# The max pass of a four-layer graph network: spreading destinations and segment marks with TensorE instead of a broadcast transfer

## The chip, the cores and the metric

The kernel runs on one core of one Trainium2 chip. The metric is the device time of one execution in microseconds, the median of several runs. A profile is one execution taken by the hardware profiler. Each engine has its own instruction queue: PE (TensorE), DVE (VectorE), ACT (ScalarE), POOL (GpSimd) and SP (SyncE, which issues transfers); they meet only through semaphores.

## The reference, cut to what matters

Four graph layers run one after the other on 6250 nodes of 128 features and 100,000 edges sorted by destination. The change touches only the third, whose messages are reduced by a maximum:

```python
def _L2_gnn_ref(h, w, src, dst, W1, b1, W2, b2, U1, c1, U2, c2):
    n = h.shape[0]
    msg_in = jnp.concatenate([h[src], h[dst], w[:, None]], axis=1)
    msg = jax.nn.relu(msg_in @ W1 + b1) @ W2 + b2
    agg = jax.ops.segment_max(msg, dst, num_segments=n)
    deg = jax.ops.segment_sum(jnp.ones((dst.shape[0],), jnp.int32), dst, num_segments=n)
    agg = jnp.where((deg > 0)[:, None], agg, jnp.zeros((), h.dtype))
    upd_in = jnp.concatenate([h, agg], axis=1)
    return jax.nn.relu(upd_in @ U1 + c1) @ U2 + c2
```

The layer before it, called the mix layer here, also gathers one row for each edge, and adds the messages up by destination.

## The kernel before

The edges lie in 832 slots of 128 edges, each slot belonging to one block of 128 nodes. The max pass works on four slots at a time (GROUP = 4), in 208 steps (QUADS); its loops turn over RING = 16 slots, that is QPL = 4 steps, and the gathered rows are kept eight steps deep (DEEP = 2). The order on each engine is written out by hand: `max_step(it, q)` stands once for each engine and puts different stages of different steps T side by side, and the semaphores hold credit, so that an engine may run ahead.

In step T the engines do this:

- **POOL** (L616 to L622) issues four indirect transfers (L621). Each gathers 128 rows of the table `tab2` (the source's part of W1) for the 128 edges of a slot. A buffer is free again when PE has signalled `mm_done` for the step eight earlier.
- **SP** (`load_rows`, L475 to L482) issues two transfers a step, four steps deep: `rows_d` (for each edge its destination within the block, and a mark that is `FAR` = -10000 where a new segment begins) is broadcast to all 128 partitions of `rowbc`, 2 x 512 bf16 values in each, 256 KB; and `w_d`, nine rows with the edge weights split into bf16 parts, goes to `w9`, 9 KB. Both wait until the scan that read the buffer is done (`run_ready`).
- **PE** (`max_step`, L1731 to L1770) has four groups of matmuls. A, for step T: one matmul of `c9` by `w9` (L1740, the edge weight's share of W1), then for each slot one identity matmul that adds the gathered rows, transposed (L1746), and three that add the destination's share through the transposed one-hot `selT` (L1748); the last signals `mm_done`. B, for T-1: W2 by the hidden values (L1755). C, for T-3: four matmuls of the running maximum by the one-hot of last edges (L1762). D, for T-2: four transposes of the scan's result (L1769), which wait for the scan.
- **DVE** (`max_step`, L1134 to L1152): the scan of T-2 (L1145), a running maximum along the edges that the marks restart, with the marks in `rowbc` and the messages in PSUM bank 2; the transposed one-hots `selT` of T+1 (L1119), 512 destinations compared with the partition's number; the one-hot of T-2 (L795), in which the numbers 0 to 127 stand in PSUM bank 7 (`iota_ps`) and the last edges `dlLT` in SBUF; then the four adds of T-3 (L805).
- **ACT**: the hidden values of T (L1396, relu), the messages of T-2 with their bias from PSUM bank 3 to bank 2 (L1401), and the copy of D's transposes to `runT` (L1406).

The mix layer gathers with L575 and builds its one-hots with the same L795, there with `iota` and `dlT` both in SBUF; SP loads no rows for it.

Of the kernel before, what the change touches and what calls it, by code (L numbers as in the profile page):

```python
# [25 lines left out]
D = 128  # L26
# [52 lines left out]
SLOT_DMAS = 11  # L79
L1, L2 = 0, 1  # L80
# [52 lines left out]
def gnn(nc, io, out):  # L133
# [5 lines left out]
    with ctx:  # L139
# [17 lines left out]
        rows_d = dram("rows_d", [2, SPAD, P], bf16)  # L157
        w_d = dram("w_d", [9, SPAD, P], bf16)
# [28 lines left out]
        c9 = sb("c9", [9, D], bf16)  # L187
# [71 lines left out]
        rows_in = [sem(f"rows_in{q}") for q in range(QPL)]  # L259
# [147 lines left out]
        iota_ps = ps[:, 7, 0:P]  # L407
        run = part(3, half, 4, 2).rearrange("p (t n) -> p t n", t=2)
        runT = part(4, 0, 0, 1).rearrange("p (g n) -> p g n", g=GROUP)
        rowbc = part(4, 0, 1, QPL).bitcast(bf16).rearrange("p (q c n) -> p q c n", q=QPL, c=2)  # L410
        w9 = part(4, 0, 1 + QPL, QPL // 2).bitcast(bf16).rearrange("p (q n) -> p q n", q=QPL)
# [34 lines left out]
        def _(sp):  # L446
# [93 lines left out]
            with sp.Fori(0, LOOPS) as i:  # L540
                for q in range(QPL):
                    load_rows(i, q)
            load_rows(LOOPS, 0)
# [21 lines left out]
        def _(pool):  # L565
# [20 lines left out]
            for k in range(3):  # L586
                pool.dma_start(c9[3 * k:3 * k + 3, :], c_d[:, :]).then_inc(c_moved, 16)
# [5 lines left out]
            for j in range(SJ):  # L593
                if j:
                    pool.wait_ge(slot_turned, j)
                    pool.wait_ge(st_slots, 16 * SLOT_DMAS * j)
                pool.indirect_dma_start(got.rearrange("p c e -> p (c e)"), None, io["edges"].rearrange("t c e -> t (c e)"),
                                        bass.IndirectOffsetOnAxis(tsi[:, j:j + 1], 0)).then_inc(ld_slots, 16)
                pool.indirect_dma_start(got_w, None, io["weights"],
                                        bass.IndirectOffsetOnAxis(tsi[:, j:j + 1], 0)).then_inc(ld_slots, 16)  # L600
                pool.wait_ge(slot_rows, j + 1)
                for c in range(2):
                    pool.dma_start(rows_d[c].rearrange("(j q) e -> j q e", q=P)[j], rr[:, c, :]).then_inc(st_slots, 16)
                for k in range(9):
                    pool.dma_start(w_d[k].rearrange("(j q) e -> j q e", q=P)[j], wpart[:, k // 3, :]).then_inc(st_slots, 16)
# [43 lines left out]
        def _(dve):  # L649
# [135 lines left out]
            for s_, n_ in ((mm_done, CREDIT), (acc_done, CREDIT), (run_ready, QPL), (hid_out, QPL),  # L785
                           (msg_done, QPL), (msg_out, QPL), (runT_done, QPL), (runT_out, QPL), (maxed, QPL), (evacuated, BANKS)):
                dve.sem_inc(s_, n_)
# [81 lines left out]
            dve.wait_ge(ld_misc, 80)  # L869
            for k in range(PARTS):  # L870
# [243 lines left out]
            def transposed_one_hots(it, q):  # L1114
# [3 lines left out]
                dve.wait_ge(rows_in[q % QPL], (it + (q // QPL)) * 32 + 32)  # L1118
                dve.tensor_scalar(selT[:, q % 2, :], rowbc[:, q % QPL, 0, :], slot_id[:, 0:1], None, ALU.is_equal).then_inc(st_ready, 1)  # L1119
# [11 lines left out]
            link(dve.tensor_copy(iota_ps, iota))  # L1131
            transposed_one_hots(0, 0)

            def max_step(it, q):  # L1134
                at = LOOPS if isinstance(it, str) else it
                T = at * QPL + q
                if stages_of(it, q, 2):
# [5 lines left out]
                    dve.wait_ge(run_ready, T + (QPL - 2))  # L1143
                    before = LOW if (isinstance(it, int) and q == 2) else run[:, (q - 3) % 2, GROUP * P - 1:GROUP * P]
                    dve.tensor_tensor_scan(run[:, (q - 2) % 2, :], rowbc[:, (q - 2) % QPL, 1, :], ps[:, 2, :], before, ALU.add, ALU.max).then_inc(run_ready, 1)  # L1145
                if not isinstance(it, str):
                    transposed_one_hots(at, q + 1)
                if stages_of(it, q, 2):

                    one_hots(dlLT, q, at * RING + (q - 2) * GROUP, iota_ps).then_inc(sel_ready, 1)  # L1150
# [92 lines left out]
        def _(act):  # L1243
# [145 lines left out]
            def max_step(it, q):  # L1389
# [7 lines left out]
                if stages_of(it, q, 1):  # L1397
# [3 lines left out]
                    act.activation(ps[:, 2, :], ps[:, 3, :], ACT.Identity, bias=col("b2")).then_inc(msg_out, 1)  # L1401
# [64 lines left out]
        def _(pe):  # L1466
# [263 lines left out]

            def max_step(it, q, deep=0, h=0):  # L1731
                at = LOOPS if isinstance(it, str) else it
                T = at * QPL + q
                if not isinstance(it, str):
# [5 lines left out]
                    pe.matmul(ps[:, q % 2, :], c9[:, :], w9[0:9, q, :], start=True, stop=False, skip_group_check=True)  # L1740
# [9 lines left out]
                    last.then_inc(mm_done, GROUP)  # L1750
                if stages_of(it, q, 1):
# [12 lines left out]
                if stages_of(it, q, 2):  # L1764
# [5 lines left out]
                    last.then_inc(runT_done, 1)  # L1770

            for h in range(DEEP):
# [150 lines left out]
```

## Time and profile before

| | us |
|---|---|
| median of three runs (5269.18 to 5272.5) | 5269.76 |
| the profiled execution, its span | 5771.7 |
| the same execution: PE busy | 4992.4 |
| PE weight loads busy | 3586.0 |
| DVE busy | 3660.0 |
| ACT busy | 2739.6 |
| POOL busy | 1847.7 |

The profiled execution is 501.9 us longer than the median. In the profile the mix layer's gathers start between 2263 and 3548 us and the max pass's between 3658 and 4936 us. A row of the timeline shows the start, the duration, the engine, the line, the operation with what it writes and reads, and in brackets how long the engine had been idle before it and what released it. "issue" stands for idle time in which the engine waited for nothing that the profile shows, "remote" for a releaser that the profile cannot name.

### The profile page before, as it was taken

To read this page: it belongs to the slowest core of one execution; us is meant where nothing else is said; L and a number is where in the kernel's file an instruction comes from. 1 tells how busy PE (TensorE), PEld (TensorE's weight loads), DVE (VectorE), ACT (ScalarE), POOL (GpSimd) and SP (SyncE) were. 2 spreads that over 40 slices of the span, in tenths; PEclk is the share of its full clock that TensorE was granted. 3 is DMA by queue.
4 is the path that set the end of the run, shared out by engine and by line. 5 is a ranking of instruction groups with operands and counts; after the bars stand their busy time and mean duration, and the time that the engine had idled before them with its cause. 6 is when DMAs were issued, how large, how long until landed. Compare 5 with 4: busy or idle time off the path is not lost.

```text
span 5771.7 us, 104492 instructions
## 1 busy us (share of the span) xinstructions
PE 4992.4 (86%) x27719; PEld 3586.0 (62%) x27720; DVE 3660.0 (63%) x9507; ACT 2739.6 (47%) x7037; POOL 1847.7 (32%) x1948
## 2 busy tenths in 40 slices
PE   5888879999999997888888888688888888899998
PEld 3444447888888885444444444566666566677775
DVE  7999994443433444666666667555555555588886
ACT  4777771111111114766677667322222222488884
POOL 0000001100000002666666665566666666111111
PEclk9999999999999998888889888799999999999999
DMA  4554556555555552111112111233333333233330
GB/s 97 161 159 157 160 160 220 197 188 179 191 185 199 194 187 72 45 45 45 45 45 46 44 45 43 79 88 86 86 88 86 87 87 86 78 115 137 137 125 28
DMA packets 388581, 650.09 MB, mean 113 GB/s; under 512 B 91140, under 2 KB 329694, under 8 KB 363179
## 3 DMA queue, kind: packets, MB, share of 16 engines
q1 hardware_dynamic: 330844, 526.22, 27.4%
q0 software_dynamic: 57424, 120.01, 8.4%
q8 instruction: 157, 2.57, 0.2%
q14 instruction: 156, 1.28, 0.1%
HBM read 511.57 MB, written 134.42 MB: 112 GB/s over the span
## 4 chain that ended last, share of the span: by engine, by line
PE 55%; another core or an unknown queue 13%; DVE 9%; issue 9%; ACT 6%; SPq 3%; DMA 3%; DVEq 2%; POOL 1%; ACTq 0%; POOLq 0%
PE ps L1634 21%; PE ps L1691 14%; PE ps L1829 8%; SPq L501 3%; PE ps L1598 2%; DMA A_d<-scaled 2%; PE ps L1690 2%; PE ps L1519 2%; ACT ps L1401 1%; ACT scaled L1294 1%; DVE rg L928 1%; ACT planes L1406 1%; DVE planes L1047 1%; DVE onehot L795 1%
## 5 line engine op out<-in xcount | busy, mean ns | idle before, releaser
L575 POOL DMA_INDIRECT rg<-tab_L,idxT x832 | 811.8, 976 | 1499.5 <-DMA tab_L<-planes 1025.9
L1634 PE MATMUL ps<-planes 128*128 128x384 bf16 (+1 forms) x7350 | 1224.6, 327 | 20.0 <-DVE planes L941 16.6
L1634 PEld LDWEIGHTS ps<-planes 128*128 128x128 f16 (+1 forms) x7350 | 1036.8, 142 | 172.2 <-issue 22.3
L1354 ACT ACTIVATE scaled<-onehot,rg 128x128 f32<-128x128 f32 x2912 | 893.2, 388 | 397.9 <-PE ps L1691 230.8
L1691 PE MATMUL ps<-scaled,rg 128*128 128x512 f32 x1664 | 1032.2, 714 | 0.0
L1690 PEld LDWEIGHTS ps<-rg,onehot 128*128 128x128 f32 x1664 | 342.7, 215 | 747.9 <-issue 401.7
L1294 ACT ACTIVATE scaled<-ps 128x392 f16 x1184 | 547.9, 499 | 209.9 <-DMA A_d<-scaled 133.4
L805 DVE TENSOR_TENSOR planes<-planes,ps 128x128 f32 x832 | 239.5, 288 | 570.0 <-remote 473.2
L928 DVE TENSOR_SCALAR rg<-onehot,planes 128x392 f16<-128x392 f16 x2368 | 580.1, 320 | 16.5 <-PE ps L1598 11.7
L1598 PE MATMUL ps<-rg 128*128 128x392 f16 x2368 | 562.6, 362 | 25.4 <-DVE rg L928 5.0
L1047 DVE TENSOR_TENSOR planes<-planes,ps 128x512 f32 x832 | 571.8, 687 | 16.0 <-issue 13.0
L1396 ACT ACTIVATE planes<-ps,cols 128x512 f32<-128x512 f32 x208 | 143.0, 687 | 912.8 <-remote 883.3
L1437 ACT ACTIVATE scaled<-ps,att 128x256 f32<-128x256 f32 x1225 | 504.1, 499 | 113.3 <-DVE dlLT L1211 38.6
L1313 ACT ACTIVATE rg<-rg 128x128 bf16<-128x128 f32 (+1 forms) x150 | 46.4, 309 | 1059.6 <-DVE rg L992 1059.6
L621 POOL DMA_INDIRECT rg<-tab_L,idxT x416 | 398.6, 958 | 281.7 <-remote 145.2
L621 POOL DMA_INDIRECT planes<-tab_L,idxT x416 | 393.4, 946 | 244.1 <-remote 146.0
L1690 PE MATMUL ps<-rg,onehot 128*128 128x5 f32 x1664 | 272.0, 234 | 221.8 <-ACT scaled L1354 64.7
L988 DVE COPY rg<-ps 128x128 f32<-128x128 f32 (+1 forms) x150 | 44.2, 295 | 574.2 <-PE ps L1634 574.2
L1045 DVE TENSOR_TENSOR planes<-planes,ps 128x5 f32 x832 | 133.9, 161 | 388.5 <-PE ps L1691 223.1
L1598 PEld LDWEIGHTS ps<-rg 128*128 128x128 f16 x2368 | 246.0, 155 | 139.7 <-issue 38.7
L1594 PE MATMUL ps<-onehot 128*128 128x1 f16 x1184 | 202.4, 171 | 112.7 <-ACT scaled L1294 83.8
L1145 DVE TENSOR_TENSOR_SCAN planes<-planes,ps 128x512 f32<-128x512 bf16 x208 | 266.1, 1279 | 52.3 <-ACT ps L1401 31.6
(282 smaller groups left out, 7790.5 us busy)
## 6 DMA issues: line engine op xcount, KB each, us to landing
planes<-A_d SPq DMA_DIRECT2D x196, 1568.0 KB, 8.4
A_d<-scaled SPq DMA_DIRECT2D x1184, 98.0 KB, 1.7
planes<-rows_d SPq DMA_DIRECT2D x209, 256.0 KB
rg<-tab_L,idxT POOLq DMA_INDIRECT x1248
planes<-tab_L,idxT POOLq DMA_INDIRECT x416
real_row<-real_d SPq DMA_DIRECT2D x200, 32.0 KB, 5.0
planes<-w_d SPq DMA_DIRECT2D x209, 9.0 KB
tab_L<-planes SPq DMA_DIRECT2D x7, 476.0 KB, 3.1
```

What stands on the lines that cost most here:

```text
L575: pool.indirect_dma_start(ring[:, q * GROUP + g, 0:width], None, table[:, :], bass.IndirectOffsetOnAxis(idxT[:, at:at + 1], 0)).then_inc(g ...
L621: pool.indirect_dma_start(max_rows[q * GROUP + g], None, tab2[:, :], bass.IndirectOffsetOnAxis(idxT[:, at:at + 1], 0)).then_inc(max_rows_i ...
L928: last = dve.tensor_scalar(key_hot[:, s % HOTS, h, :], key_row, colT[:, 0, h, s:s + 1], None, ALU.is_equal)
L1047: dve.tensor_tensor(at, at, ps[:, 2 * (s % 4), :].rearrange("p (m n) -> p m n", n=P), ALU.add).then_inc(acc_done, 1)
L1294: act.activation(strips[:, b, :], flat[:, bass.ds(banks[b], KEYS)], ACT.Copy).then_inc(evacuated, 1)
L1354: last = act.activation(scaled[:, s % 4, m * P:(m + 1) * P], onehot[:, q % 2, g, :], ACT.Copy, scale=ring[:, s, D + m:D + m + 1])
L1437: last = act.activation(gate[:, t % 4, :, :, j], ps_adv(q).rearrange("p (i n) -> p i n", i=2), ACT.Sigmoid, bias=att[:, 2 * k + j, 0:1])
L1598: last = pe.matmul(flat[:, bass.ds(banks[2 * b + 1], KEYS)], src_hot[:, s // HOTS % 2, :, k * HOTS + s % HOTS], key_hot[:, s % HOTS, k, :] ...
L1634: last = pe.matmul(ps_agg(u), a_blk[n % ABUF][:, 0:w, k], q_rows[l % 2][:, k].rearrange("p t n -> p (t n)"), start=(k == 0), stop=(k == BL ...
L1690: pe.matmul(ps[:, 2 * (s % 4) + 1, 0:MIX + 1], onehot[:, q % 2, g, :], ring[:, s, D:D + MIX + 1], start=True, stop=True)
L1691: pe.matmul(ps[:, 2 * (s % 4), :], ring[:, s, 0:D], scaled[:, s % 4, :], start=True, stop=True).then_inc(mm_done, 1)
L1829: last = pe.matmul(ps_pair(q), rows_view(3)[:, 2 * k + j, :], weight[t % 3][:, :, :, j].rearrange("p i n -> p (i n)"), start=(k == 0 and j ...
```

## The change

`rows_d` and its broadcast go. `w_d` gets two more rows for each edge, the marks (row 9) and the destinations (row 10), so SP issues one transfer of 11 rows a step, now eight buffers deep (RDEEP), and a buffer is free when its marks have been spread (`marks_spread`). `c9` becomes `c11` with zeros in rows 9 and 10, so that L1740 takes no notice of them. PE gets two matmuls a step with a selector `row_of` (11 rows, one of which is all ones) that copies one row to all 128 partitions: `spread_dl`, behind group A, writes the destinations of step T+1 to PSUM bank 7, and a second, at the end of the step, writes the marks of T-1 to bank 2. DVE then reads the destinations and the marks from PSUM; ACT writes the messages to SBUF (`msgs`) in place of bank 2; the numbers of the one-hot are read from SBUF (`iota`), since bank 7 is taken.

```diff
-        iota_ps = ps[:, 7, 0:P]
+        marks_ps, dl_ps = ps[:, 2, :], ps[:, 7, :]
...
-            def load_rows(it, q):
-                sp.wait_ge(run_ready, it * QPL + q + 1)
-                s0 = it * RING + q * GROUP
-                sp.dma_start(rowbc[:, q], rows_d[:, bass.ds(s0, GROUP), :].rearrange("(o c) g e -> o c (g e)", o=1).broadcast_to([P, 2, GROUP * P])
-                             ).then_inc(rows_in[q], 16)
-                sp.dma_start(w9[0:9, q, :], w_d[:, bass.ds(s0, GROUP), :].rearrange("k g e -> k (g e)")).then_inc(rows_in[q], 16)
+            def load_rows(it, r):
+                sp.wait_ge(marks_spread, it * RDEEP + r + 1)
+                sp.dma_start(rows11[0:ROWS11, r, :], w_d[:, bass.ds((it * RDEEP + r) * GROUP, GROUP), :].rearrange("k g e -> k (g e)")
+                             ).then_inc(rows_in[r], 16)
...
-                    pool.dma_start(rows_d[c].rearrange("(j q) e -> j q e", q=P)[j], rr[:, c, :]).then_inc(st_slots, 16)
-                for k in range(9):
+                    pool.dma_start(w_d[(AT_DL, AT_MARK)[c]].rearrange("(j q) e -> j q e", q=P)[j], rr[:, c, :]).then_inc(st_slots, 16)
+                for k in range(ROWS9):
...
-            def one_hots(dl, t, first_slot, numbers=iota):
-                a = numbers.rearrange("p (o n) -> p o n", o=1).broadcast_to([P, GROUP, P])
+            def one_hots(dl, t, first_slot):
+                a = iota.rearrange("p (o n) -> p o n", o=1).broadcast_to([P, GROUP, P])
...
+            dve.memset(c11[:, :], 0.0)
+            for k, at in enumerate((AT_MARK, AT_DL)):
+                dve.tensor_copy(row_of[:, k, :], ident[0:ROWS11, at:at + 1].broadcast_to([ROWS11, D]))
...
-                dve.wait_ge(rows_in[q % QPL], (it + (q // QPL)) * 32 + 32)
-                dve.tensor_scalar(selT[:, q % 2, :], rowbc[:, q % QPL, 0, :], slot_id[:, 0:1], None, ALU.is_equal).then_inc(st_ready, 1)
+                dve.wait_ge(dl_spread, it * QPL + q + 1)
+                dve.tensor_scalar(selT[:, q % 2, :], dl_ps, slot_id[:, 0:1], None, ALU.is_equal).then_inc(st_ready, 1)
...
-            link(dve.tensor_copy(iota_ps, iota))
...
+                    dve.wait_ge(marks_spread, T + (RDEEP - 1))
-                    dve.tensor_tensor_scan(run[:, (q - 2) % 2, :], rowbc[:, (q - 2) % QPL, 1, :], ps[:, 2, :], before, ALU.add, ALU.max).then_inc(run_ready, 1)
+                    dve.tensor_tensor_scan(run[:, (q - 2) % 2, :], marks_ps, msgs, before, ALU.add, ALU.max).then_inc(run_ready, 1)
...
-                    act.activation(ps[:, 2, :], ps[:, 3, :], ACT.Identity, bias=col("b2")).then_inc(msg_out, 1)
+                    act.activation(msgs, ps[:, 3, :], ACT.Identity, bias=col("b2")).then_inc(msg_out, 1)
...
+            def spread_dl(deep, r):
+                pe.wait_ge(rows_in[r % RDEEP], (deep + r // RDEEP) * 16 + 16)
+                pe.matmul(dl_ps, row_of[:, 1, :], rows11[0:ROWS11, r % RDEEP, :], start=True, stop=True).then_inc(dl_spread, 1)
...
-                    pe.matmul(ps[:, q % 2, :], c9[:, :], w9[0:9, q, :], start=True, stop=False, skip_group_check=True)
+                    pe.matmul(ps[:, q % 2, :], c11[:, :], rows11[0:ROWS11, h * QPL + q, :], start=True, stop=False, skip_group_check=True)
...
+                    spread_dl(deep, h * QPL + q + 1)
...
+                if stages_of(it, q, 1):
+                    pe.wait_ge(run_ready, T + (QPL - 1))
+                    r = QUADS - 1 if isinstance(it, str) else h * QPL + q - 1
+                    pe.matmul(marks_ps, row_of[:, 0, :], rows11[0:ROWS11, r % RDEEP, :], start=True, stop=True).then_inc(marks_spread, 1)
```

Where the new instructions stand is seen best on PE. In the loop of the max pass before, this follows the last matmul of group A (each row: line, instruction, what it writes and reads, and the semaphores that it waits for):

```order
L1753 REGISTER_ALU
L1755 MATMUL ps<-planes,matB 128x512 [waits msg_out,hid_out]
L1758 REGISTER_ALU
L1759 REGISTER_ALU [waits runT_out]
L1760 REGISTER_ALU [waits sel_ready]
L1762 MATMUL ps<-onehot,planes 128x128 [waits acc_done]
L1762 MATMUL ps<-onehot,planes 128x128 x3
L1769 MATMUL ps<-cst,planes 128x128 [waits runT_out,run_ready]
L1769 MATMUL ps<-cst,planes 128x128 x3
L435 ISA
L435 TENSOR_LOAD blk
L1740 MATMUL ps<-planes,c 128x512 [waits hid_out,st_ready,max_rows_in1]
```

The same place on PE after (the lines have moved by 12 or 13):

```order
L1740 ISA
L1741 MATMUL ps<-planes,row_of 128x512 [waits rows_in1]
L1766 REGISTER_ALU
L1768 MATMUL ps<-planes,matB 128x512 [waits msg_out,hid_out]
L1771 REGISTER_ALU
L1772 REGISTER_ALU [waits runT_out]
L1773 REGISTER_ALU [waits sel_ready]
L1775 MATMUL ps<-onehot,planes 128x128 [waits acc_done]
L1775 MATMUL ps<-onehot,planes 128x128 x3
L1782 MATMUL ps<-cst,planes 128x128 [waits runT_out,run_ready]
L1782 MATMUL ps<-cst,planes 128x128 x3
L1788 MATMUL ps<-planes,row_of 128x512 [waits run_ready]
```

L1741 has come between groups A and B, and L1788 between group D and the load of the next block numbers.

On DVE, one step of the loop before, from the scan to the first wait of the adds:

```order
L1139 REGISTER_ALU
L1145 SCALAR_TENSOR_TENSOR planes<-planes,ps 128x512 [waits run_ready,runT_done,msg_out]
L1117 REGISTER_ALU
L1119 TENSOR_SCALAR planes<-planes,slot_id 128x512 [waits rows_in2,mm_done]
L795 ISA
L795 TENSOR_TENSOR onehot<-ps,dlLT 128x512
L435 REGISTER_ALU
L435 TENSOR_LOAD blk
L803 REGISTER_ALU [waits maxed]
```

The same step on DVE after:

```order
L1144 REGISTER_ALU
L1150 REGISTER_ALU [waits run_ready,runT_done,msg_out]
L1152 SCALAR_TENSOR_TENSOR planes<-ps,planes 128x512 [waits marks_spread]
L1123 REGISTER_ALU
L1125 TENSOR_SCALAR planes<-ps,slot_id 128x512 [waits dl_spread,mm_done]
L798 ISA
L798 TENSOR_TENSOR onehot<-cst,dlLT 128x512
L440 REGISTER_ALU
L440 TENSOR_LOAD blk
L806 REGISTER_ALU [waits maxed]
```

Nothing has changed places on DVE; the three instructions read from other memories (`planes` is SBUF, `ps` PSUM, `cst` SBUF), and two of the waits are for PE's spreads.

## Rows read from the trace of the kernel before

**Rows 1.** The page: span, and the DMA issues of the broadcast.

```profile
span 5771.7 us, 104492 instructions
...
planes<-rows_d SPq DMA_DIRECT2D x209, 256.0 KB
```

**Rows 2.** Gathers by line: count, duration min/median/max in ns, first and last start.

```profile
L575 POOL DMA_INDIRECT rg<-tab_L,idxT x832: 942/947/4547, 2263.1 to 3547.6; - x167
...
L621 POOL DMA_INDIRECT planes<-tab_L,idxT x416: 942/947/957, 3683.5 to 4935.8; - x139
```

**Rows 3.** Timeline of one max step: start us, duration us, engine, line, idle before.

```profile
4300.88 0.38 PE L1740 MATMUL ps<-planes,c 9*128 9x512 bf16 x1
...
4306.98 0.38 PE L1740 MATMUL ps<-planes,c 9*128 9x512 bf16 x1
4307.23 0.95 POOL L621 DMA_INDIRECT rg<-tab_L,idxT  x1 [0.30 <-issue]
...
4309.23 0.19 PEld L1746 LDWEIGHTS ps<-cst,rg 128*128 128x128 f32 x1 [1.22 <-issue]
...
4309.37 0.69 ACT L1396 ACTIVATE planes<-ps,cols 128x512 f32<-128x512 f32 x1 [4.38 <-remote]
...
4309.61 0.95 POOL L621 DMA_INDIRECT rg<-tab_L,idxT  x1 [1.43 <-remote]
...
4309.69 1.55 DVE L805 TENSOR_TENSOR planes<-planes,ps 128x128 f32 x4 [2.54 <-remote]
```

**Rows 4.** Timeline from the last gather on: the steps left over.

```profile
4935.84 0.95 POOL L621 DMA_INDIRECT planes<-tab_L,idxT  x1 [0.30 <-issue]
...
4949.43 0.33 DVE L1119 TENSOR_SCALAR planes<-planes,slot_id 128x512 bf16<-128x512 bf16 x1
...
4949.68 0.37 SPq L480 DMA_DIRECT2D planes<-rows_d  x1
...
4950.82 0.09 PEld L1740 LDWEIGHTS ps<-planes,c 9*128 9x128 bf16 x1 [0.17 <-issue]
4950.82 0.38 PE L1740 MATMUL ps<-planes,c 9*128 9x512 bf16 x1
...
4951.14 0.49 PE L1746 MATMUL ps<-cst,planes 128*128 128x128 f32 x2
...
4955.30 0.38 PE L1740 MATMUL ps<-planes,c 9*128 9x512 bf16 x1
```

**Rows 5.** Busy us of PE, PEld, DVE, ACT, POOL by stretch; granted clock; DMA share.

```profile
2275.00:3565.00 1290.00, 1082.58 (x3327) 555.73 (x3327) 872.22 (x2289) 892.37 (x2908) 801.71 (x826) 0.88 0.19 45
3700.00:4900.00 1200.00, 966.22 (x6733) 719.72 (x6734) 618.30 (x1343) 338.50 (x578) 736.48 (x779) 0.98 0.32 86
```

**Rows 6.** DVE and ACT instructions by line, columns as in rows 2.

```profile
L1119 DVE TENSOR_SCALAR planes<-planes,slot_id x209: 326/328/570, 3680.2 to 4967.0; 128x512 bf16<-128x512 bf16 x105
...
L795 DVE TENSOR_TENSOR onehot<-cst,dlT x209: 628/684/752, 2266.1 to 3559.8; 128x512 f32<-128x512 f32 x105
L795 DVE TENSOR_TENSOR onehot<-ps,dlLT x208: 665/683/687, 3705.9 to 4974.6; 128x512 f32<-128x512 f32 x104
...
L1396 ACT ACTIVATE planes<-ps,cols x208: 682/687/699, 3685.1 to 4966.6; 128x512 f32<-128x512 f32 x104
...
L1401 ACT ACTIVATE ps<-ps,cols x208: 652/654/665, 3703.8 to 4971.5; 128x512 f32<-128x512 f32 x104
```

**Rows 7.** Gathers, 2300 to 3500 and 3900 to 4700 us: busy us, mean ns, idle before.

```profile
L575 POOL DMA_INDIRECT rg<-tab_L,idxT x776 | 754.4, 972 | 446.0 <-issue 212.6 <-PE ps L1691 153.8 <-remote 79.6
...
L621 POOL DMA_INDIRECT rg<-tab_L,idxT x262 | 247.8, 946 | 156.5 <-remote 96.6 <-issue 59.9
```

**Rows 8.** Timelines of DVE and POOL: a one-hot and a gather that starts inside it.

```profile
2318.15 0.68 DVE L795 TENSOR_TENSOR onehot<-cst,dlT 128x512 f32<-128x512 f32 x1
...
2318.21 1.45 POOL L575 DMA_INDIRECT rg<-tab_L,idxT  x1 [0.31 <-issue]
...
3776.74 0.68 DVE L795 TENSOR_TENSOR onehot<-ps,dlLT 128x512 f32<-128x512 f32 x1
...
3777.00 0.95 POOL L621 DMA_INDIRECT rg<-tab_L,idxT  x1 [0.31 <-issue]
```

More of the change, by code:

```diff
@@ L79 @@
 SLOT_DMAS = 11
+ROWS9 = 9
+ROWS11 = ROWS9 + 2
+AT_MARK, AT_DL = ROWS9, ROWS9 + 1
+RDEEP = 2 * (RING // GROUP)
 L1, L2 = 0, 1
@@ L156, in gnn @@
         blk_d = dram("blk_d", [SPAD], i32)
-        rows_d = dram("rows_d", [2, SPAD, P], bf16)
-        w_d = dram("w_d", [9, SPAD, P], bf16)
+        w_d = dram("w_d", [ROWS11, SPAD, P], bf16)
         c_d = dram("c_d", [3, D], bf16)
@@ L186, in gnn @@
         pick = sb("pick", [PARTS * MIX, MIX, P])
-        c9 = sb("c9", [9, D], bf16)
+        c11 = sb("c11", [ROWS11, D], bf16)
+        row_of = sb("row_of", [ROWS11, 2, D], bf16)
         bn = sb("bn", [P, 2 * CHUNKS, 6])
@@ L258, in gnn @@
         sig_ready = sem("sig_ready")
-        rows_in = [sem(f"rows_in{q}") for q in range(QPL)]
+        rows_in = [sem(f"rows_in{q}") for q in range(RDEEP)]
+        dl_spread, marks_spread = sem("dl_spread"), sem("marks_spread")
         st_ready = sem("st_ready")
@@ L406, in gnn @@
         hidT = part(3, half, 1, 2).rearrange("p (t n) -> p t n", t=2)
-        iota_ps = ps[:, 7, 0:P]
+        marks_ps, dl_ps = ps[:, 2, :], ps[:, 7, :]
         run = part(3, half, 4, 2).rearrange("p (t n) -> p t n", t=2)
         runT = part(4, 0, 0, 1).rearrange("p (g n) -> p g n", g=GROUP)
-        rowbc = part(4, 0, 1, QPL).bitcast(bf16).rearrange("p (q c n) -> p q c n", q=QPL, c=2)
-        w9 = part(4, 0, 1 + QPL, QPL // 2).bitcast(bf16).rearrange("p (q n) -> p q n", q=QPL)
+        rows11 = part(4, 0, 1, RDEEP // 2).bitcast(bf16).rearrange("p (q n) -> p q n", q=RDEEP)
+        msgs = part(4, 0, 1 + RDEEP // 2, 1)
         far = pl[:, 4, (1 + QPL + QPL // 2) * 512:(1 + QPL + QPL // 2) * 512 + (DEEP - 1) * RING * D].rearrange("p (r w) -> p r w", w=D)
@@ L539, in _ @@
             sp.wait_ge(st_slots, 16 * SLOT_DMAS * SJ)
[L540 to L543, printed above, removed]
+            with sp.Fori(0, QUADS // RDEEP) as i:
+                for r in range(RDEEP):
+                    load_rows(i, r)
+            load_rows(QUADS // RDEEP, 0)
             sp.wait_ge(unlooped, LAYERS * VB)
@@ L586, in _ @@
             for k in range(3):
-                pool.dma_start(c9[3 * k:3 * k + 3, :], c_d[:, :]).then_inc(c_moved, 16)
+                pool.dma_start(c11[3 * k:3 * k + 3, :], c_d[:, :]).then_inc(c_moved, 16)
             pool.wait_ge(c_moved, 48)
@@ L785, in _ @@
             for s_, n_ in ((mm_done, CREDIT), (acc_done, CREDIT), (run_ready, QPL), (hid_out, QPL),
-                           (msg_done, QPL), (msg_out, QPL), (runT_done, QPL), (runT_out, QPL), (maxed, QPL), (evacuated, BANKS)):
+                           (msg_done, QPL), (msg_out, QPL), (runT_done, QPL), (runT_out, QPL), (maxed, QPL), (marks_spread, RDEEP), (evacuated, BANKS)):
                 dve.sem_inc(s_, n_)
@@ L1148, in max_step @@
                 if stages_of(it, q, 2):
-                    one_hots(dlLT, q, at * RING + (q - 2) * GROUP, iota_ps).then_inc(sel_ready, 1)
+                    one_hots(dlLT, q, at * RING + (q - 2) * GROUP).then_inc(sel_ready, 1)
                 if stages_of(it, q, 3):
@@ L1770, in max_step @@
                     last.then_inc(runT_done, 1)
+                if stages_of(it, q, 1):
+                    pe.wait_ge(run_ready, T + (QPL - 1))
+                    r = QUADS - 1 if isinstance(it, str) else h * QPL + q - 1
+                    pe.matmul(marks_ps, row_of[:, 0, :], rows11[0:ROWS11, r % RDEEP, :], start=True, stop=True).then_inc(marks_spread, 1)
+            spread_dl(0, 0)
             for h in range(DEEP):
```

## The prediction

> **What bounds the kernel now.** I read the page's first line and its DMA issues first, then the two gather lines, then one max step in the timeline, then the steps left over when the gathers had ended. The profiled execution took 5771.7 us [rows 1]; the median of the runs is 5269.76 us, 501.9 us less. A time read off the trace may not exist in an unprofiled run, so I ask first where the 501.9 us sit.
>
> Two rows hold the gathers of the layer before (832, L575) and of this pass (L621) [rows 2]. First to last start of the 832 is 1284.5 us for 831 pitches, 1.546 us each, 6.18 us for four. The max pass's second form runs from slot 16 to slot 831: 1252.3 us for 815 pitches, 6.15 us for four, one step.
>
> In one step [rows 3] L1740 starts 6.10 us after the one before it. A gather takes 0.95 us and the next follows 0.30 us behind, so four take 5.0 us; then POOL idles 1.43 us for a releaser that the profile cannot name ("remote"). TensorE stands still for 1.22 us in the middle of a group ("issue"). At 4309.23 us PE goes on, and within half a microsecond ScalarE (idle 4.38), POOL (1.43) and VectorE (2.54) do too. Four engines set free at once by nobody is no data dependence. I take it for a stop that comes with the profiled gathers.
>
> Three readings back this. Both gather passes have the same 6.2 us, although the first loads no rows through SP. If both passes unprofiled run at POOL's own pace, 4 x (0.95 + 0.30) = 5.0 us, the profiler's part is 208 x (6.18 - 5.0) + 208 x (6.15 - 5.0) = 245 + 239 = 484 of the 501.9 us. And the pass has a stretch without gathers: the last begins at 4935.84 us, and steps go on behind it [rows 4]. L1740 starts at 4950.82 and 4955.30, 4.48 us apart, with no stop, while SP still issues its broadcast (L480 at 4949.68).
>
> So unprofiled I put the max pass at POOL's 5.0 us a step, with TensorE's 4.48 us close behind it. VectorE is busy 618.3 of 1200 us [rows 5], 0.515 x 6.15 = 3.2 us a step; ScalarE 338.5, 1.7 us. Neither bounds.
>
> **The change part by part.** *Removed: the broadcast,* 256 KB for each of 209 loads [rows 1]. The DMA engines are busy 0.32 of the pass against 0.19 in the layer before [rows 5]; the difference is roughly this transfer. Nothing waits for it: it is issued steps ahead into four buffers, and its issue stops neither PE nor POOL [rows 4]. Its removal is worth 0 by these rows. SP, freed of one issue in two, was not late, and the new load is eight steps deep instead of four. The set-up stores as many rows as before; a memset and two copies of 512 elements come once, each at most 0.7 us by the one-hot's row [rows 6], at the start of the program beside loads: 0.
>
> *Added on PE: two matmuls a step,* 11 rows by 512 columns in bf16. Nearest row: L1740, nine rows by 512. The matmul behind it starts 0.32 us later [rows 4]. The spread of destinations stands in a packed row of matmuls: 0.32. The spread of marks stands at the end of a step, where PE idles 0.17 us ahead of the next L1740 [rows 4]: 0.15 if it fills that gap, 0.32 if the gap stays. PE's step goes from 4.48 to 4.95 or 5.12 us. In a pass at POOL's 5.0 this costs 0 to 0.12 us a step, 0 to 24 us over 208. I take the low end: the gap is the sequencer loading block numbers while no matmul is queued, and a matmul ahead of it can cover that. The cover is nearly used up, though: without POOL ahead of it the two cost 0.47 to 0.64 us a step.
>
> *Moved: VectorE's three reads.* L1119 read bf16 from SBUF in 0.33 us [rows 6]; now it reads fp32 in PSUM. The nearest row of 512 fp32 elements with an operand in PSUM is the one-hot itself, 0.68 us. So +0.35 us a step, VectorE 3.2 to 3.6 us of 5.0: hidden. It also waits now for the spread, which PE issues behind group A; queued behind it on VectorE are the one-hots and the four adds. In the tail [rows 4] L1119 ran at 4949.43 and the L1740 that needs it at 4950.82, so 1.39 - 0.33 = 1.06 us of slack take the 0.35. The scan still has one operand in SBUF and one in PSUM, the roles exchanged: I count 0; no row shows the other form, and VectorE's spare 1.4 us would hide a tenth either way. The marks' new wait sits behind a scan that PE's transposes already wait for, so PE waits for nothing new. ScalarE's L1401 writes SBUF instead of PSUM: 0.69 us like L1396 for 0.65 [rows 6], hidden.
>
> *Moved: the one-hot's numbers, from PSUM to SBUF.* This looks free, 0.683 against 0.684 us [rows 6], but it reaches POOL. The mix layer builds its one-hots with both inputs in SBUF. A gather that starts inside one takes 1.45 us in place of 0.95: one-hot at 2318.15, gather at 2318.21 [rows 8]. In the max pass, with the numbers in PSUM, a gather that starts inside the one-hot takes its usual 0.95 (3776.74 and 3777.00). By the means, gathers take 972 ns in the mix layer and 946 ns in the max pass [rows 7]; four a step, 4 x 0.026 = 0.10 us. Both passes run one such one-hot for four gathers, so I take that mean over: 0.10 x 208 = +21 us. From below: 0, if no gather ever starts inside a one-hot. From above: one gather in each step hit at its start, 0.50 x 208 = +104 us. I take the low-middle value, since it is a mean over 776 gathers at offsets that drift.
>
> The Trainium skill, "SBUF — State Buffer", section "Who interferes with whom", states this: a VectorE instruction with two SBUF inputs contends with a GpSimd instruction that reads SBUF, one with at most one such input does not. The trace agrees (1.45 against 0.95 us), and the rule speaks against this change. The same section says that a tensor_scalar in a 2-port mode also locks GpSimd out; by that L1119 would stop hurting the gathers once it reads PSUM, and the sum would shrink. Here the rows leave nothing to give back [rows 7]: 946 ns with an L1119 in every step.
>
> **Sum:** 0 (transfer) + 0 (PE, covered) + 0 (VectorE, ScalarE, covered) + 21 (POOL) = +21 us: 5269.76 + 21 = **5290 us**. The profiled execution would move by about the same, 5772 to some 5790 us.
>
> **The rivals.** *Gathers locked in step with the one-hot.* In a pass paced by POOL every engine follows the gathers at a fixed distance, so the same gather may be hit in each step. +45 to +104 us; I price it at +75: 5345. For it: the pass is periodic. Against it: a delayed gather moves itself off.
>
> *PE is the bound unprofiled.* If POOL's 0.30 us gaps are partly the profiler's, POOL runs faster than 4.5 us a step, and PE's 4.48 sets the pace. Then the two matmuls show in full: 0.47 to 0.64 x 208 = +98 to +133 us, less if POOL stood between 4.48 and 5.0: some +60 to +133, at the middle 5365. Against it: the 484 of 501.9 us need no such thing.
>
> *The transfer does cost time (faster).* The stop inside group A may be real and belong to the max pass's own transfers, which share 16 DMA engines with the gathers. Then an unprofiled step is longer than 5.0 us and loses the excess: at most (6.15 - 5.0) x 208 = -239 us, at half of that 5150 us. It decides from the point where the excess is more than the 0.1 us that POOL loses, some 0.15 us a step. For it: 209 x 256 KB = 53 MB less, and a DMA share of 0.32. Against it: the mix layer stops just as long with no such transfer, and the tail has the transfer and no stop.
>
> *It changes nothing:* one-hots fall between the gathers, 5270 us.
>
> **How the numbers follow.** Forecast case (POOL-bound; 0 to 45 us, the 21 and at most 24 of PE's): 0.52, of which 0.21 lies within 10.5 us of before. Locked gathers: 0.12. PE-bound: 0.16. Transfer costs time: 0.17, nearly all of it faster by over 10.5 us. Nothing at all: 0.03. A change of 0.2%, 10.5 us, is about what a measurement of this kernel can tell from none. Faster 0.18, same 0.26, slower 0.56. The range takes in the forecast case, locked gathers up to +104, most of the PE-bound case and the smaller gains of the transfer case: 5200 to 5385 us; outside are the large gains (0.10) and the dearest PE case (0.05).
>
> **What would show it.** In the profile of after: gathers of about 1.45 us that start inside a max-pass one-hot, and the gather mean of the pass above 946 ns. Steps behind the last gather growing from 4.48 to about 4.95 us, with 0.32 us from the spread to what follows. L1119's successor at 0.68 us. The DMA share down to about 0.19. The stop in group A still there, shorter by what PE's work grows, with the profiled step still above 6.1 us. The forecast is wrong if the time falls by more than 10 us, which makes the transfer a cost, or if it rises by 60 or more, which means PE was the bound or the gathers lock.

## The result: slower by 43 us, and TensorE is the new bound

The changed kernel takes 5312.88 us (5310.13 to 5315.88, four runs) against 5269.47 us (5266.4 to 5272.5) for the kernel before: a ratio of 1.0081, 95% interval 1.0069 to 1.0094, or +43.4 us. The sign was forecast and the range holds the time; the size is twice the forecast +20, and the experiments below show that the added time has another owner than the one that my sum named.

The page of the kernel after, its first line and the loads that are left, answers [rows 1]; the broadcast's row is gone:

```profile
span 5308.2 us, 105119 instructions
...
planes<-w_d SPq DMA_DIRECT2D x209, 11.0 KB
```

This profiled execution is as long as the unprofiled runs and has no stop in group A. A second profile of the unchanged kernel (the first experiment below) has none either, so the 501.9 us between the profile before and its median did belong to that one profile: from first to last start the gathers of the max pass take 1019.2 us there, against 1252.3 in [rows 2]. From here on, times of before are read from the second profile, whose span is 5272.0 us. The gathers of the max pass there, count and duration min/median/max in ns and the first and last start, as in [rows 2]:

```profile
L621 POOL DMA_INDIRECT planes<-tab_L,idxT x416: 940/944/1075, 3441.3 to 4460.5; - x139
```

and in the kernel after:

```profile
L624 POOL DMA_INDIRECT planes<-tab_L,idxT x416: 940/945/1457, 3439.3 to 4489.0; - x139
```

Over the same 815 pitches that is 5.00 us a step before and 5.15 after. The first was the forecast's 5.0. The second has two possible owners, because gathers of up to 1.46 us are there, as foreseen, and TensorE has no idle time left. The busy table of 3500 to 4400 us (PE, PEld, DVE, ACT, POOL, then granted clock and DMA share), first the second profile of before, as in [rows 5]:

```profile
3500.00:4400.00 900.00, 834.45 (x6311) 658.98 (x6310) 585.33 (x1266) 351.48 (x542) 680.91 (x720) 0.97 0.41 107
```

then after:

```profile
3500.00:4400.00 900.00, 900.00 (x6472) 647.39 (x6470) 655.81 (x1224) 344.38 (x525) 687.24 (x699) 1.00 0.20 53
```

PE went from 834 to all of 900 us. One of its steps in the kernel after, with the one-hot and the gather that meet in it (timeline, start and duration in us):

```profile
3949.47 0.37 PE L1752 MATMUL ps<-planes,c 11*128 11x512 bf16 x1
...
3949.77 0.49 PE L1758 MATMUL ps<-cst,planes 128*128 128x128 f32 x2
...
3951.69 0.39 PE L1741 MATMUL ps<-planes,row_of 11*128 11x512 bf16 x1
3952.01 1.12 PE L1768 MATMUL ps<-planes,matB 128*128 128x512 f32 x2
...
3952.97 1.05 PE L1775 MATMUL ps<-onehot,planes 128*128 128x128 f32 x8
3952.98 0.68 DVE L798 TENSOR_TENSOR onehot<-cst,dlLT 128x512 f32<-128x512 f32 x1
3953.26 1.21 POOL L624 DMA_INDIRECT planes<-tab_L,idxT  x1 [0.30 <-issue]
3953.86 0.60 PE L1782 MATMUL ps<-cst,planes 128*128 128x128 f32 x4
3954.39 0.39 PE L1788 MATMUL ps<-planes,row_of 11*128 11x512 bf16 x1
3954.62 0.37 PE L1752 MATMUL ps<-planes,c 11*128 11x512 bf16 x1
```

and a step of the second profile of before in which PE did not wait:

```profile
3954.44 0.38 PE L1740 MATMUL ps<-planes,c 9*128 9x512 bf16 x1
...
3954.75 0.49 PE L1746 MATMUL ps<-cst,rg 128*128 128x128 f32 x2
...
3956.58 1.08 PE L1755 MATMUL ps<-planes,matB 128*128 128x512 f32 x2
...
3957.49 1.05 PE L1762 MATMUL ps<-onehot,planes 128*128 128x128 f32 x8
...
3958.38 0.60 PE L1769 MATMUL ps<-cst,planes 128*128 128x128 f32 x4
3958.92 0.38 PE L1740 MATMUL ps<-planes,c 9*128 9x512 bf16 x1
```

From start to start, before and after:

| piece of PE's step | before | after |
|---|---|---|
| weight matmul to the first of group A | 0.31 | 0.30 |
| group A, up to the next matmul | 1.83 | 1.92 |
| spread of destinations | | 0.32 |
| B | 0.91 | 0.96 |
| C | 0.89 | 0.89 |
| D | 0.54 | 0.53 |
| spread of marks | | 0.23 |
| the step | 4.48 | 5.15 |

The two matmuls bring 0.55 us of their own and 0.14 us at the seams of A and B, that is, in the longer way from one group to the next. So POOL's 5.15 us and PE's 5.15 us are the same number, and the trace alone does not say which of them leads. That is what the runs are for.

### The profile page after: what moved, and what is told of

Same layout as the page of the kernel before. It is cut to its first block, busy times and chain, and to the rows that moved or that the text cites. A ratio compares the mean times of both kernels' runs of the same rounds, so it can differ in the third digit from the quotient of the medians.

```text
span 5308.2 us, 105119 instructions
## 1 busy us (share of the span) xinstructions
PE 4900.9 (92%) x28136; PEld 3498.7 (66%) x28137; DVE 3773.2 (71%) x9509; ACT 2762.3 (52%) x7037; POOL 1862.7 (35%) x1948
## 4 chain that ended last, share of the span: by engine, by line
PE 61%; POOL 14%; DVE 10%; issue 7%; DMA 3%; SPq 2%; ACT 2%; ACTq 0%; DVEq 0%; POOLq 0%
PE ps L1641 23%; POOL rg L578 14%; PE ps L1848 8%; PE ps L1758 5%; PE ps L1768 4%; DVE rg L934 4%; PE ps L1775 3%; PE ps L1760 3%; SPq L504 2%; PE ps L1605 2%; PE ps L1526 2%; PE ps L1782 2%; DMA A_d<-scaled 2%; DVE rg L930 1%; PE ps L1741 1%
## 5 line engine op out<-in xcount | busy, mean ns | idle before, releaser
L1361 ACT ACTIVATE scaled<-onehot,rg 128x128 f32<-128x128 f32 x2912 | 873.8, 387 | 177.2 <-DMA rg<-tab_L,idxT 161.7
L1698 PE MATMUL ps<-scaled,rg 128*128 128x512 f32 x1664 | 908.6, 636 | 0.0
L1697 PEld LDWEIGHTS ps<-rg,onehot 128*128 128x128 f32 x1664 | 284.1, 189 | 593.4 <-DVE planes L1053 463.7
L624 POOL DMA_INDIRECT planes<-tab_L,idxT x416 | 409.2, 984 | 126.7 <-issue 126.4
L1697 PE MATMUL ps<-rg,onehot 128*128 128x5 f32 x1664 | 255.1, 224 | 107.2 <-DVE planes L1053 61.5
L1152 DVE TENSOR_TENSOR_SCAN planes<-ps,planes 128x512 f32<-128x512 f32 x208 | 266.7, 1282 | 27.6 <-issue 25.2
```

The lines of the kernel that those rows point to most:

```text
L624: pool.indirect_dma_start(max_rows[q * GROUP + g], None, tab2[:, :], bass.IndirectOffsetOnAxis(idxT[:, at:at + 1], 0)).then_inc(max_rows_i ...
L1361: last = act.activation(scaled[:, s % 4, m * P:(m + 1) * P], onehot[:, q % 2, g, :], ACT.Copy, scale=ring[:, s, D + m:D + m + 1])
L1697: pe.matmul(ps[:, 2 * (s % 4) + 1, 0:MIX + 1], onehot[:, q % 2, g, :], ring[:, s, D:D + MIX + 1], start=True, stop=True)
L1698: pe.matmul(ps[:, 2 * (s % 4), :], ring[:, s, 0:D], scaled[:, s % 4, :], start=True, stop=True).then_inc(mm_done, 1)
```

## The experiments

Theory P is the prediction's: POOL paces the pass, and the gathers that the one-hots lengthen are the cost. Theory T: PE's step is the bound, and the longer gathers only hold POOL at PE's pace.

**The kernel before, once more.** No edit.

> The kernel before, unchanged, for a second profile. Theory P (POOL paces the unprofiled max pass before the change, at its own 5.0 us for four gathers) expects, if this profile is free of the stop in group A, steps of 4.95 to 5.0 us with TensorE waiting for gathers. A theory that TensorE or the transfer paced it expects steps of 4.5 to 4.9 us, or over 5.05 us.

One run of 5273.81 us; the rows are above. POOL's own pace is 5.00 us. PE needs 4.48 us and waits for gathers. The first line is L1740 (count, duration in ns, first and last start), those under it what ended PE's idle time before it (us in total, times):

```profile
L1740 PE MATMUL ps<-planes,c x208: 371/384/604, 3438.2 to 4464.6; 9*128 9x512 bf16 x104
...
  DMA planes<-tab_L,idxT: 74.9, 65
  issue: 62.6, 145
  DMA rg<-tab_L,idxT: 54.5, 51
```

In the kernel after no gather is among them:

```profile
L1752 PE MATMUL ps<-planes,c x208: 371/374/578, 3436.3 to 4500.7; 11*128 11x512 bf16 x104
...
  issue: 9.6, 3
  DVE planes L1125: 7.0, 1
```

First to last start over 207 steps, PE went from 1026.4 to 1064.4 us, +38.0 us, with no wait for a gather.

**The longer gathers taken away from the changed kernel.** The one-hot reads its numbers in PSUM; what it reads there are the spread destinations, so its values are not the reference's, and PE waits for it before it spreads the next ones.

```diff
...
-                    one_hots(dlLT, q, at * RING + (q - 2) * GROUP).then_inc(sel_ready, 1)
+                    one_hots(dlLT, q, at * RING + (q - 2) * GROUP, dl_ps[:, 0:P]).then_inc(sel_ready, 1)
...
+                    pe.wait_ge(sel_ready, selected(L2, T - 3))
                     spread_dl(deep, h * QPL + q + 1)
```

> The changed kernel, with the one-hot of the max pass reading its numbers from PSUM (it reads the spread destinations there, so the one-hot's values are not the reference's; its shape and duration are). No gather can meet an instruction of VectorE with two SBUF inputs in the max pass. Theory P (POOL is still the bound after the change, and the longer gathers are the whole cost): gathers back at 0.945 us, steps of 5.0 us, 0.15 x 208 = 31 us less than the changed kernel, 5280 us. Rival T (TensorE is the bound after the change at 5.15 us a step; the longer gathers only keep POOL at TensorE's pace and cost nothing): gathers back at 0.945 us, time unchanged at 5312 us, and POOL runs ahead until it waits for free buffers.

5312.36 us (5311.41 to 5318.48): no change against 5312.88. The gathers are short again, at most 956 ns in the form below. (In every run here some of the pass's first 13 gathers take up to 1.75 us; behind them none of this run is over 961 ns.) POOL now waits, 70 times, for buffers that PE has not freed:

```profile
L624 POOL DMA_INDIRECT planes<-tab_L,idxT x416: 938/944/956, 3441.8 to 4468.5; - x139
...
  PE ps L1760: 30.6, 70
```

In its timeline POOL's idle time ahead of every fourth gather is 0.46 us instead of 0.30, for PE:

```profile
4299.94 0.94 POOL L624 DMA_INDIRECT planes<-tab_L,idxT  x1 [0.47 <-PE ps L1760]
...
4305.09 0.94 POOL L624 DMA_INDIRECT rg<-tab_L,idxT  x1 [0.46 <-PE ps L1760]
```

5.15 us apart, the same as with the long gathers. Theory P falls: its whole cost was removed, and the time did not move.

**PE's added work taken away.** The two spreads are cut to 8 columns, which leaves the other destinations and marks unspread, once with the one-hot as the change has it, once with the numbers in PSUM too.

```diff
-                pe.matmul(dl_ps, row_of[:, 1, :], rows11[0:ROWS11, r % RDEEP, :], start=True, stop=True).then_inc(dl_spread, 1)
+                pe.matmul(dl_ps[:, 0:8], row_of[:, 1, :], rows11[0:ROWS11, r % RDEEP, 0:8], start=True, stop=True).then_inc(dl_spread, 1)
...
-                    pe.matmul(marks_ps, row_of[:, 0, :], rows11[0:ROWS11, r % RDEEP, :], start=True, stop=True).then_inc(marks_spread, 1)
+                    pe.matmul(marks_ps[:, 0:8], row_of[:, 0, :], rows11[0:ROWS11, r % RDEEP, 0:8], start=True, stop=True).then_inc(marks_spread, 1)
```

> The changed kernel, with the two spreading matmuls cut from 512 columns to 8 (the other destinations and marks are left unspread, so the values are not the reference's); the one-hot still has both inputs in SBUF. TensorE's step falls from 5.15 to about 4.7 us. Theory P: the time stays within 10 us of the changed kernel, 5302 to 5315 us, since POOL's longer gathers set it. Rival T: it falls back to POOL's pace, 5.0 us plus what the one-hots then cost a gather, 5270 to 5290 us.

5291.72 us (5288.51 to 5298.65), ratio to before 1.0037 (1.0023 to 1.0051). It falls by 21 us, where P expected at most some 10; T had asked for 5270 to 5290 us, and the time lies 1.7 us above that. It stops 20 us above before.

> Both edits together: spreads of 8 columns, and the one-hot's numbers in PSUM (values not the reference's). Both theories: POOL alone paces the pass at 4 x 1.25 = 5.0 us, about the time of the kernel before, 5265 to 5275 us. The difference to the run with thin spreads alone is the price of the meeting of one-hots and gathers in a pass that POOL paces: theory P 20 to 40 us, rival T leaves it open between 0 and 20.

5272.47 us (5267.82 to 5282.32) beside 5271.72 for before: 1.0001 (0.9992 to 1.001). With both gone, the change costs nothing. Between these two runs lies the price of the meeting of one-hots and gathers, 19.3 us, in a pass that POOL paces. The gathers of 3500 to 4400 us (busy us, mean ns), with thin spreads alone:

```profile
L624 POOL DMA_INDIRECT planes<-tab_L,idxT x355 | 342.6, 965 | 108.2 <-issue 107.9 <-PE ps L1760 0.3
```

and with the numbers in PSUM as well:

```profile
L624 POOL DMA_INDIRECT planes<-tab_L,idxT x354 | 334.1, 944 | 107.9 <-issue 107.9
```

4 x 0.021 x 208 = 17 us of the 19.3 are in the means.

**PE's work alone, on the kernel before.**

```diff
+                    for _ in range(3):
+                        pe.matmul(ps[:, q % 2, :], c9[:, :], w9[0:9, q, :], start=True, stop=True, skip_group_check=True)
                     pe.matmul(ps[:, q % 2, :], c9[:, :], w9[0:9, q, :], start=True, stop=False, skip_group_check=True)
```

> The kernel before with three more matmuls of L1740's form at the start of each group A (their result is overwritten by L1740 itself), nothing else changed: the broadcast, the one-hot's numbers in PSUM and all waits stay. By the 0.22 to 0.32 us of such a matmul TensorE's step goes from 4.48 to 5.1 or 5.4 us. Theory P for the changed kernel (TensorE is not its bound at two such matmuls): 5270 to 5290 us. Rival T: TensorE's work alone gives a pace of 5.1 us and more, 5300 to 5360 us, with no gather over 0.96 us.

5305.39 us (5303.97 to 5306.26) beside 5272.88: 1.0059 (1.0045 to 1.0074), +32.5 us: in T's range of 5300 to 5360 and above P's. PE is busy all of the 900 us, with the broadcast still running (share 0.41):

```profile
3500.00:4400.00 900.00, 900.00 (x6676) 660.86 (x6674) 567.92 (x1229) 342.08 (x528) 679.37 (x717) 1.00 0.41 105
```

The timeline shows the step, 5.12 us from one row to the next, so three matmuls in a row cost 5.12 - 4.48 = 0.64 us, 0.21 us each. T had also expected no gather over 0.96 us; the longest behind the first 13 takes 1.08 us, as in the kernel before (what makes it is shown in the last section), and from the second step on PE waits for none:

```profile
4000.02 0.82 PE L1741 MATMUL ps<-planes,c 9*128 9x512 bf16 x3
4000.67 0.37 PE L1742 MATMUL ps<-planes,c 9*128 9x512 bf16 x1
...
4005.14 0.82 PE L1741 MATMUL ps<-planes,c 9*128 9x512 bf16 x3
```

**The transfer alone.** The broadcast of before goes to one partition instead of 128; each buffer is loaded in full once, ahead of the loop, and later steps compare with those first values.

```diff
-                sp.dma_start(rowbc[:, q], rows_d[:, bass.ds(s0, GROUP), :].rearrange("(o c) g e -> o c (g e)", o=1).broadcast_to([P, 2, GROUP * P])
+                sp.dma_start(rowbc[0:1, q], rows_d[:, bass.ds(s0, GROUP), :].rearrange("(o c) g e -> o c (g e)", o=1)
...
```

> The kernel before with the broadcast cut from 128 partitions to one, after one full load of each buffer (so later steps compare with the first destinations and marks; the values are not the reference's). Waits, issues and the number of transfers stay. Theories P and T: the transfer cost nothing, the time of the kernel before within 5 us. The rival that the transfer cost time expects 10 us or more below before.

5269.4 us (5265.37 to 5275.46) beside 5272.88: 0.9993 (0.9984 to 1.0002). Whatever the transfer costs, it is at most 0.16%, 8 us, and may be nothing. The added loads hide no gain: the gathers of the pass, in the form of [rows 2], take 1019.6 us from 3441.9 to 4461.5, against 1019.2 before.

**The one-hot's numbers alone, on the kernel before.**

```diff
-                    one_hots(dlLT, q, at * RING + (q - 2) * GROUP, iota_ps).then_inc(sel_ready, 1)
+                    one_hots(dlLT, q, at * RING + (q - 2) * GROUP).then_inc(sel_ready, 1)
```

> The kernel before with one edit: the one-hot of the max pass reads its numbers from SBUF (iota), as the changed kernel does. TensorE's work and the broadcast stay. Theory P: gathers that start inside a one-hot take up to 0.5 us longer and POOL is the bound, so +20 us (the mean of the mix layer) to +43 us (the whole of the measured change). Rival T leaves open whether gathers and one-hots meet when POOL sets the pace: 0 to +20 us.

5297.98 us (5291.5 to 5303.32) beside 5272.88: 1.0043 (1.0029 to 1.0057), +25.1 us. One operand moved from PSUM to SBUF, in an instruction that takes no longer for it, costs 25 us through another engine. That lies in P's range of +20 to +43 and above T's of 0 to +20: where POOL leads, P had the price right. The edit changes no semaphore, and still an instruction of VectorE lengthens one of GpSimd: the first section's "they meet only through semaphores" is too narrow. The mean of the gathers:

```profile
L621 POOL DMA_INDIRECT planes<-tab_L,idxT x351 | 343.5, 979 | 107.0 <-issue 103.9 <-PE ps L1748 3.0
```

A timeline of this run shows how much of a meeting is paid:

```profile
3955.76 0.67 DVE L795 TENSOR_TENSOR onehot<-cst,dlLT 128x512 f32<-128x512 f32 x1
3956.03 1.22 POOL L621 DMA_INDIRECT rg<-tab_L,idxT  x1 [0.30 <-issue]
```

The gather starts 0.40 us before the one-hot's end and takes 0.28 us more than its 0.94. In [rows 8] it was 0.62 us before the end and 0.50 us more, in the step of after 0.40 and 0.27. It pays what is left of the one-hot, less about 0.12 us. Over the whole pass the gathers that start inside a one-hot take 24.0 us more here than 0.944 us each, and 17.7 us more in the run with thin spreads alone.

**Half of the change.** The marks are spread by PE and the scan reads them in PSUM, the messages go to SBUF; the destinations stay a broadcast of 128 KB, and the numbers stay in bank 7.

```diff
...
-                    dve.tensor_tensor_scan(run[:, (q - 2) % 2, :], rowbc[:, (q - 2) % QPL, 1, :], ps[:, 2, :], before, ALU.add, ALU.max).then_inc(run_ready, 1)
+                    dve.wait_ge(marks_spread, T + (QPL - 1))
+                    dve.tensor_tensor_scan(run[:, (q - 2) % 2, :], marks_ps, msgs, before, ALU.add, ALU.max).then_inc(run_ready, 1)
...
+                if stages_of(it, q, 1):
+                    pe.wait_ge(run_ready, T + (QPL - 1))
+                    pe.matmul(marks_ps, row_of[:, :], w9[0:10, (q - 1) % QPL, :], start=True, stop=True).then_inc(marks_spread, 1)
```

> One half of the change: PE spreads the marks (one matmul of ten rows by 512 columns a step, scan from PSUM, messages in SBUF), the destinations stay in a broadcast transfer, now 128 KB, and the one-hot's numbers stay in PSUM. Rival T, by now the theory (TensorE becomes the bound only when its step exceeds POOL's 5.0 us): 5265 to 5277 us, the time of the kernel before, with TensorE's own step, read behind the last gather, at 4.7 to 4.8 us. If the scan's new operands or the marks' wait were part of the cost, 5280 us or more.

5276.89 us (5272.96 to 5282.78) beside 5275.25: 1.0004 (0.9994 to 1.0013). PE's step where it does not wait is 4.69 us, 0.21 us above before's 4.48:

```profile
4441.59 0.37 PE L1746 MATMUL ps<-planes,c 10*128 10x512 bf16 x1
4446.28 0.37 PE L1746 MATMUL ps<-planes,c 10*128 10x512 bf16 x1
```

(The expectation put it at 4.7 to 4.8.) A spread that fits under POOL's 5.0 us is free, and the scan's exchanged operands and the new wait cost nothing that the interval of -0.06% to +0.13% would show.

**The whole change, the matmuls put together.** Both spreads stand next to the weight matmul: marks of T-2, weights of T, destinations of T+1.

```diff
...
+                    marks_of(it, q, h, T)
                     pe.matmul(ps[:, q % 2, :], c11[:, :], rows11[0:ROWS11, h * QPL + q, :], start=True, stop=False, skip_group_check=True)
+                    spread_dl(deep, h * QPL + q + 1)
...
-                    spread_dl(deep, h * QPL + q + 1)
...
-                if stages_of(it, q, 1):
-                    pe.wait_ge(run_ready, T + (QPL - 1))
-                    r = QUADS - 1 if isinstance(it, str) else h * QPL + q - 1
-                    pe.matmul(marks_ps, row_of[:, 0, :], rows11[0:ROWS11, r % RDEEP, :], start=True, stop=True).then_inc(marks_spread, 1)
```

> The changed kernel, whole and with all its values, with the two spreading matmuls put on either side of the weight matmul at the start of group A (marks of T-2, weights of T, destinations of T+1) in place of behind group A and at the step's end. Three matmuls in a row cost TensorE 0.21 us each in the run with three more of them, so its step should be 4.48 + 2 x 0.21 = 4.9 us, under POOL's 5.0. Theory T: POOL paces again, with the one-hots' price of 19 to 26 us left over the kernel before: 5288 to 5300 us, TensorE waiting for gathers, 10 to 25 us less than the changed kernel. If the spreads' place does not matter, or the marks' wait now holds PE up ahead of group A, 5310 us or more.

5294.96 us (5293.08 to 5299.09) beside 5267.44: 1.0056 (1.0042 to 1.0069), +27.5 us, 18 us less than the change as it stands (16 us less, each against its own runs of the kernel before). PE's step where it does not wait is 4.91 us: the three matmuls are 0.23, 0.21 and 0.31 us apart, and PE waits for gathers again:

```profile
3956.35 0.39 PE L1749 MATMUL ps<-planes,row_of 11*128 11x512 bf16 x1
3956.58 0.37 PE L1762 MATMUL ps<-planes,c 11*128 11x512 bf16 x1
3956.79 0.37 PE L1741 MATMUL ps<-planes,row_of 11*128 11x512 bf16 x1
3957.10 0.49 PE L1769 MATMUL ps<-cst,planes 128*128 128x128 f32 x2
...
3961.83 0.39 PE L1749 MATMUL ps<-planes,row_of 11*128 11x512 bf16 x1 [0.50 <-DMA rg<-tab_L,idxT]
```

What is left over before fits the one-hots' price: the gathers that start inside one take 25.0 us more over the pass than 0.944 us each. The run with both, spreads together and numbers in PSUM, was not made. No version here beats the kernel before: POOL's 5.0 us a step lies under all of them. A PSUM bank for the numbers beside both spreads was not tried; by the run with both causes gone, which ties, I would expect it to tie at best.

## Why the prediction was half right

- **The bound before: right.** POOL at 5.0 us a step, PE at 4.48. The second profile gives 5.00 and 4.48. Only the reason that I gave for the stop of 1.2 us was wrong: it does not come with profiled gathers, since later profiles have the same gathers and no stop. It belonged to that one profile, and its cause stays open. So the two signs built on it failed, a profiled step still above 6.1 us and a profiled execution of some 5790 us: they are 5.15 and 5308.2 us.
- **The transfer at 0: right.** The run without it lies 3.5 us below, with an interval that takes in zero.
- **VectorE and ScalarE at 0: right.** L1119's successor takes 0.75 us, forecast 0.68, and moving the scan's operands is free in the run with the marks alone.
- **The one-hot at +21 us: right as a price, wrong as the cause here.** Where POOL paces the pass it measures 19.3 us on the changed kernel and 25.1 us on the kernel before. In the change as made it costs nothing, since the time is the same without it. The rule of the Trainium skill that I weighed ("SBUF — State Buffer", section "Who interferes with whom") holds in these rows: 1.22 us with two SBUF inputs, 956 ns at most with one. Its other half, on a tensor_scalar in a 2-port mode, I set aside on rows that could not show it: in that first profile two gathers of the whole pass start inside L1119, with 0.06 us of it left. In the second they meet more often and the rule holds there too (rows in the last section), but it is worth little: L1119 lengthens the gathers of the pass before by 1.65 us in all.
- **PE at 0, "covered": this is the step that failed.** I wrote 4.95 or 5.12 us, took the low end and called it hidden under 5.0. It measures 5.15. The spread of marks was in its bounds (0.23 of 0.15 to 0.32); the spread of destinations was 0.32 as forecast, but breaking the packed row of group A adds 0.09 us in front of it and 0.05 us behind it, a seam that I did not count. That put PE 0.15 us above POOL: 0.15 x 208 = 31 us, and PE, no longer tied to the gathers, starts its last step 11.7 us behind the last gather (4489.0 to 4500.7) instead of 4.1 (4460.5 to 4464.6), 7.6 us more. The two make 39 us, beside the 38.0 by which the pass on PE grew; the profiled spans differ by 36.2 us. The medians differ by 43.4, with an interval from 36 to 50, and no run here says where the remaining 5 us would lie.
- **The two prices do not add.** A step takes the longer of PE's 5.15 and POOL's 5.0 + 0.1. My forecast case held "0 to 45 us, the 21 and at most 24 of PE's", an addition where a maximum stands. That the sign was right and the time inside the range is luck: the term that should have carried it, the gathers, carries nothing, and the term put at 0 carries it all. The rival with PE as the bound had the right bound afterwards, for a wrong reason: PE did not pace the pass before. My sign for it, a rise of 60 us or more, stood too high, since PE is the bound here at 43.
- **Locked gathers, the rival at +75 us: it happens, and is harmless.** After the change the fourth gather meets the one-hot in 202 of 208 steps and takes 0.16 us more on average, and the time is the same without it; POOL, faster than PE, drifts ahead until a one-hot pushes it back by just the difference, 5.15 - 5.0.

## What to carry to other kernels

Where two engines run at nearly the same pace (here 5.0 and 4.48 us a step), work added to the second is free up to the gap and paid in full beyond it; take the maximum of the two, with the seams that a matmul makes in a packed row counted in, not the low end. A delay seen on one engine (a gather of 1.2 us) can be a follower's drift against the real bound: remove it, and see whether the time falls or the engine waits for the other one instead. When an operand moves between SBUF and PSUM, ask what the other engines do meanwhile, not only how long the instruction takes.

## What the runs showed of the hardware

One more matmul of 512 columns in bf16 costs 0.21 us in a row of its like (the run with three more) and 0.46 us, with its seams, between two groups (the spread of destinations in the changed kernel). A gather that starts inside a VectorE instruction with two SBUF inputs pays what is left of it less some 0.12 us: 0.11 to 0.13 us less in all 348 gathers that start more than 0.03 us behind the one-hot's start and with more than 0.2 us of it left (behind the first 13 of the pass, in the changed kernel and the runs with thin spreads alone, with the numbers alone and with the spreads together). One with an operand in PSUM costs it nothing.

A tensor_scalar that reads bf16 in SBUF does the same to a gather. In the second profile of before, L1119 has 0.26 us left when this gather starts, and the gather takes 0.13 us more than its 0.94:

```profile
3935.40 0.33 DVE L1119 TENSOR_SCALAR planes<-planes,slot_id 128x512 bf16<-128x512 bf16 x1
3935.47 1.07 POOL L621 DMA_INDIRECT planes<-tab_L,idxT  x1 [0.31 <-issue]
```

Of the 20 gathers over 0.97 us in that pass, its first 13 left out, 19 start inside L1119. L1119's successor, which reads PSUM, does not do it, here in the run with the spreads together, with 0.57 us left:

```profile
3647.15 0.73 DVE L1125 TENSOR_SCALAR planes<-ps,slot_id 128x512 bf16<-128x512 f32 x1
3647.31 0.95 POOL L624 DMA_INDIRECT rg<-tab_L,idxT  x1 [0.30 <-issue]
```

The broadcast does disturb the gathers, but out of sight. Without it PE waits for them often and briefly; this is what L1744, the L1740 of that run, waits for (us in total, times), 0.55 us each time against 1.15 us for the same line of L1740 above:

```profile
  DMA planes<-tab_L,idxT: 92.7, 169
```

With the broadcast, in the second profile of before, a gather that lands late stops PE for 1.82 us, and from the second pair on the matmuls that follow are slow (timeline):

```profile
3969.76 0.38 PE L1740 MATMUL ps<-planes,c 9*128 9x512 bf16 x1 [1.82 <-DMA planes<-tab_L,idxT]
...
3970.56 0.75 PE L1746 MATMUL ps<-cst,planes 128*128 128x128 f32 x2
```

0.75 us for the pair that takes 0.44 elsewhere. The granted clock of the stretch is 0.66 of full speed, against 1.00 in six microseconds before, the first of the wait among them (last columns: clock, DMA share, GB/s):

```profile
3963.00:3969.00 6.00, 4.94 (x40) 3.78 (x38) 4.07 (x11) 2.54 (x4) 4.60 (x5) 1.00 0.48 140
3970.00:3975.00 5.00, 5.00 (x28) 4.04 (x28) 1.81 (x3) 1.02 (x2) 3.78 (x5) 0.66 0.39 107
```

So part of the stretch ran at the lower of TensorE's two levels, after PE had idled. From 3500 to 4400 us the clock granted is 0.97 with the broadcast (the row of before in the first section) and 1.00 in the run without it:

```profile
3500.00:4400.00 900.00, 817.82 (x6302) 640.39 (x6300) 579.36 (x1262) 350.34 (x540) 680.64 (x720) 1.00 0.21 55
```

PE catches up at 4.48 us a step under POOL's 5.0, which is why removing the transfer gains nothing here. In the run with three more matmuls, which PE paces with the broadcast running, PE waits for no gather from the second step on and the granted clock is 1.00: there too the broadcast costs nothing that shows.
